# Two attention layers in one kernel: groups written out, causal value products in fp32r passes, and a second engine for splits in the self stage

### What does this kernel compute?

```python
# layer 0: half of the heads look at a 7 x 7 neighbourhood ("na"), half at all 2304 tokens ("self")
x_na = na_attention(qkv_na, rpb)            # 8 heads of 32
x_self = self_attention(qkv_self)           # 8 heads of 32: softmax(q k^T) v, N = 2304
out = jnp.concatenate([x_na, x_self], axis=-1) @ W_proj + b_proj
...
# layer 1: 8 heads of 64 over 2304 tokens = N x T = 48 x 48, causal along T
att = jnp.einsum('bhqd,bhkd->bhqk', q, k) * (1.0 / math.sqrt(hd))
att = att.reshape(B, H, N, T, N, T)
att = att + bias_t + bias_p
causal = jnp.tril(jnp.ones((T, T), dtype=bool))
att = jnp.where(causal[None, None, None, :, None, :], att, -jnp.inf)
att = jax.nn.softmax(att.reshape(B, H, L, L), axis=-1)
y = att @ v
y = y.transpose(0, 2, 1, 3).reshape(B, L, C) @ Wo
...
x = x + _L0_conv_ref(_gn(x), ...)
x = x + _L1_conv_ref(_gn(x), ...)
```

### What was edited?

Four things change together.

1. The hardware loops over groups (and over pairs of heads in na) are written out. The barrier between projection and attention is gone, waits on single semaphores stand in its place, and TensorE no longer waits at the barrier behind an na group and between two self or two causal groups.
2. In the causal stage ScalarE writes the exponential twice, GpSimd subtracts (PLO1) for all 126 key blocks of a group, and the value product is three fp32r passes: high value x high part, low value x high part, high value x low part. Values are split into high and low by ScalarE and VectorE.
3. The order of the causal units is changed, and queries are read back from device memory, as the buffers of QHc and QLc now hold the split exponentials.
4. In the self stage 2 of the 4 key blocks that were not split now are: ScalarE's second write takes both blocks of these steps, and VectorE makes the subtraction, out of SBUF.

The self stage's split, and the causal units:

```diff
-SPLIT = [[True, p % 2 == 0] for p in range(PAIRS)]
-LOWS = sum(map(sum, SPLIT))
-LOW_AT = {}
+BY_POOL = [[True, p % 2 == 0] for p in range(PAIRS)]
+BY_DVE = [[False, p % 4 == 1] for p in range(PAIRS)]
+SPLIT = [[x or y for x, y in zip(*of)] for of in zip(BY_POOL, BY_DVE)]
+LOWS, LOWS_DVE = (sum(map(sum, x)) for x in (BY_POOL, BY_DVE))
+LOW_AT, DVE_AT = {}, {}
...
-CAUSAL_UNITS = list(zip([0, 1] * TG, [0, 0, 1, 1, 2, 2, 3, 3, 4, 4, 5, 5]))
+CAUSAL_UNITS = list(zip([0, 1] * TG, [2, 3, 4, 5, 5, 4, 3, 2, 1, 1, 0, 0]))
```

The barriers and the groups:

```diff
-        def phase_end(eng, n):
+        def phase_end(eng, n, go_on=False):
 
             eng.drain().then_inc(s_bar, 1)
-            hold(eng, s_bar, ENGINES * n)
...
+            if not go_on:
+                hold(eng, s_bar, ENGINES * n)
...
-                with eng.Fori(0, G0) as g:
+                phase_end(eng, next(ends))
+                for g in range(G0):
                     proj("na", b, g)
-                    phase_end(eng, ph + g * 2 + 3)
                     na(b, g)
-                    phase_end(eng, ph + g * 2 + 4)
-                with eng.Fori(0, G0) as g:
+                    phase_end(eng, next(ends), go_on)
+                for g in range(G0):
                     proj("self", b, g)
-                    phase_end(eng, ph + g * 2 + (3 + 2 * G0))
                     selfa(b, g)
-                    phase_end(eng, ph + g * 2 + (4 + 2 * G0))
+                    phase_end(eng, next(ends), go_on and g + 1 < G0)
...
-                with eng.Fori(0, G1) as g:
+                phase_end(eng, next(ends))
+                for g in range(G1):
                     proj("causal", b, g)
-                    phase_end(eng, ph + g * 2 + (5 + 4 * G0))
                     causal(b, g)
-                    phase_end(eng, ph + g * 2 + (6 + 4 * G0))
+                    phase_end(eng, next(ends), go_on and g + 1 < G1)
```

SyncE, queries through device memory:

```diff
+                        if c:
+
+                            hold(sp, c_qd, (b * G1 + g) * (2 * NCH * 16) + 32 * c)
                         for u in range(QSLOTS):
-                            if CAUSAL_UNITS[u][1] == c:
-                                hold(sp, s_lo, gi * (2 * NCH) + 2 * (c + 1))
+                            if CAUSAL_UNITS[u][1] == c - 1:
                                 if u < 2:
                                     max_queries(u)
                                 score_queries(u)
+                        hold(sp, s_lo, gi * (2 * NCH) + 2 * (c + 1))
+                        for i, q in enumerate((QHc, QLc)):
+                            sp.dma_start(q_d[i, :, cols], q[:, cols].bitcast(F32)).then_inc(c_qd, 16)
...
-                src = QHc[D1 * j:D1 * j + D1, c * CH:(c + 1) * CH].bitcast(F32)
-                src = src.rearrange("p (o n) -> p o n", o=1).to_broadcast([D1, NG1, CH])
+                src = bass.AP(q_d.tensor, D1 * j * T + c * CH, [[T, D1], [0, NG1], [1, CH]])
```

TensorE in the self and the causal stage:

```diff
                     if SPLIT[p][k]:
-                        pe.wait_ge(f_lp, u0 * LOWS + (u * LOWS + LOW_AT[p, k] + 1))
+                        if BY_POOL[p][k]:
+                            pe.wait_ge(f_lp, u0 * LOWS + (u * LOWS + LOW_AT[p, k] + 1))
+                        else:
+                            pe.wait_ge(f_ld, u0 * LOWS_DVE + (u * LOWS_DVE + DVE_AT[p, k] + 1))
                         mm(OU[u % 2], VX[:, t, j, :], PHI[:, n % 3, part], start=(t == 0), stop=False)
                         last = mm(OU[u % 2], VX[:, t, j, :], PLO[:, n % 3, part],
                                   start=False, stop=(t == NT - 1))
...
-                    pe.wait_ge(c_ex, n0 + (CREDIT + n - 1))
+                    pe.wait_ge(c_eh, n0 + (CREDIT + n - 1))
...
-                    pe.wait_ge(c_ex, n0 + (CREDIT + n + 1))
-                    o = (n % 3) * 2 * CH + k * CH
-                    last = mm(OU[u % 2], VF[:, t, j, :], Pb[:, o:o + CH], start=(t == 0),
+                    pe.wait_ge(c_lp, gi * TILES1 + (TILE_AT[n] + k + 1))
+                    part = slice(k * CH, (k + 1) * CH)
+                    mm(OU[u % 2], V1[:, t, j, 0:V1W], PHI1[:, n % 3, part], start=(t == 0), stop=False)
+                    mm(OU[u % 2], V1[:, t, j, V1W:2 * V1W], PHI1[:, n % 3, part], start=False, stop=False)
+                    last = mm(OU[u % 2], V1[:, t, j, 0:V1W], PLO1[:, n % 3, part], start=False,
                               stop=(n == LAST1[u] and k == len(tiles) - 1))
                     if k == len(tiles) - 1:
```

ScalarE in the causal stage:

```diff
+                    if n == 0:
+
+                        act.wait_ge(c_qd, (gi + 1) * (2 * NCH * 16))
                     o = (n % 3) * 2 * CH
                     nc.scalar.activation(Pb[:, o:o + w * CH].rearrange("p (k n) -> p k n", k=w),
                                          ST[:, n % 2, 0:w, 0:CH], ACT.Exp).then_inc(c_ex, 1)
+                    nc.scalar.activation(PHI1[:, n % 3, 0:w * CH].rearrange("p (k n) -> p k n", k=w),
+                                         ST[:, n % 2, 0:w, 0:CH], ACT.Exp).then_inc(c_eh, 1)
```

VectorE in the self stage:

```diff
+                def low(n):
+
+                    dve.wait_ge(f_eh, u0 * PAIRS + (CREDIT + n + 1))
+                    part = slice(CH, 2 * CH)
+                    nc.vector.tensor_tensor(PLO[:, n % 3, part], Pb[:, (n % 3) * 2 * CH + CH:(n % 3 + 1) * 2 * CH],
+                                            PHI[:, n % 3, part].bitcast(F32), ALU.subtract).then_inc(f_ld, 1)
+
                 for n in range(UNITS * PAIRS):
-                    for it in beside(n // PAIRS, n % PAIRS):
+                    items = beside(n // PAIRS, n % PAIRS)
+                    for it in items[:1]:
+                        item(*it)
+                    if n and BY_DVE[(n - 1) % PAIRS][1]:
+                        low(n - 1)
+                    for it in items[1:]:
                         item(*it)
```

GpSimd:

```diff
-                    for k in range(sum(SPLIT[n % PAIRS])):
...
+            def causal(b, g):
+                gi = b * G1 + g
+                n0 = gi * NSTEP
+                for n in range(NSTEP):
+                    u, p = STEPS1[n]
+
+                    hold(pool, c_eh, n0 + (CREDIT + n + 1))
+                    for k in range(len(causal_pairs(u)[p])):
+                        o = (n % 3) * 2 * CH + k * CH
+                        nc.gpsimd.tensor_tensor(PLO1[:, n % 3, k * CH:(k + 1) * CH], Pb[:, o:o + CH],
+                                                PHI1[:, n % 3, k * CH:(k + 1) * CH].bitcast(F32), ALU.subtract)\
+                            .then_inc(c_lp, 1)
+
+            run_phases(pool, setup, load, nothing, proj, na, selfa, causal, nothing, nothing)
```

More of the change, by code:

```diff
@@ L103 @@
 PAIRS = NT // 2
-SPLIT = [[True, p % 2 == 0] for p in range(PAIRS)]
-LOWS = sum(map(sum, SPLIT))
-LOW_AT = {}
+BY_POOL = [[True, p % 2 == 0] for p in range(PAIRS)]
[3 more added lines that the diff above has]
+LOW_AT, DVE_AT = {}, {}
 for _p in range(PAIRS):
     for _k in range(2):
-        if SPLIT[_p][_k]:
-            LOW_AT[_p, _k] = len(LOW_AT)
+        for _at, _of in ((LOW_AT, BY_POOL), (DVE_AT, BY_DVE)):
+            if _of[_p][_k]:
+                _at[_p, _k] = len(_at)
 VW = 2 * D0 + 1
@@ L161 @@
 LAST1 = [STEP_AT[u, len(causal_pairs(u)) - 1] for u in range(UNITS1)]
+TILE_AT = [0]
+for _u, _p in STEPS1:
+    TILE_AT.append(TILE_AT[-1] + len(causal_pairs(_u)[_p]))
+TILES1 = TILE_AT[-1]
 def causal_banks(u):
@@ L275, in build @@
         v_d = dram("v_d", (T, P))
+        q_d = dram("q_d", (2, P, T))
         tt_d = dram("tt_d", (8, P, TTW))
@@ L295, in build @@
                      ("QB", [P, QSLOTS, NG1, CH], F32R),
-                     ("QM", [P, 2, NG1, CH], F32R), ("VF", [P, NT, H1, V1W], F32)],
+                     ("QM", [P, 2, NG1, CH], F32R), ("V1", [P, NT, H1, 2 * V1W], F32R)],
                     [("yT", [P, 2, KC, CH], F32), ("res", [P, 2, CH], F32), ("xs", [P, NT, C], F32),
@@ L301, in build @@
         QHc, QLc, KA, KB = o["QHc"], o["QLc"], o["KA"], o["KB"]
-        QA, QB, QM, VF = o["QA"], o["QB"], o["QM"], o["VF"]
+        QA, QB, QM, V1 = o["QA"], o["QB"], o["QM"], o["V1"]
+        PHI1, PLO1 = (x[:, :].rearrange("p (s n) -> p s n", s=3) for x in (QHc, QLc))
         yT, res, xs, sk, gt = o["yT"], o["res"], o["xs"], o["sk"], o["gt"]
@@ L367, in build @@
         s_add = sem("s_add")
+        s_qc = sem("s_qc")
         s_tt = sem("s_tt")
@@ L417, in build @@
         f_lp = sem("f_lp")
+        f_ld = sem("f_ld")
         f_pv = sem("f_pv")
@@ L422, in build @@
         c_cst = sem("c_cst")
+        c_vh = sem("c_vh")
+        c_qd = sem("c_qd")
+        c_eh = sem("c_eh")
+        c_lp = sem("c_lp")
         c_kb = sem("c_kb")
@@ L447, in build @@
         ENGINES = 5
-        PH = 2 + 2 * G0 + 2 * G0 + 2 + 2 * G1 + 2
         SAVES = (3 + KC * NCH // 2) * 16
@@ L456, in hold, with run_phases @@
             eng.sem_inc(s_held, 1)
-        def phase_end(eng, n):
+        def phase_end(eng, n, go_on=False):
             eng.drain().then_inc(s_bar, 1)
-            hold(eng, s_bar, ENGINES * n)
-        def run_phases(eng, setup, load, norm, proj, na, selfa, causal, outp, final):
```

(100 more changed lines are left out.)

### Where does the old version spend its time?

One profiled execution on the slowest core, in us unless ns is written; L12 is line 12 of the kernel. 1 busy time (PEld: TensorE's weight loads), 2 busy tenths in 40 slices (PEclk: granted clock), 3 DMA queues, 4 the chain that ended last, 5 costly groups with the idle time before them and its releaser, 6 DMA issues.

```text
span 4797.6 us, 77269 instructions
## 1 busy us (share of the span) xinstructions
PE 4389.7 (91%) x21728; PEld 3094.7 (65%) x21728; DVE 2602.8 (54%) x6435; ACT 2343.2 (49%) x4021; POOL 1608.8 (34%) x1735
## 2 busy tenths in 40 slices
PE   5898999899989999999979899998999899989899
PEld 3887666566646566666659776665666566666665
DVE  3655677376655353636246557764775563636362
ACT  1665778478722323223236657774777222323232
POOL 1432888388800000000013328883887000000000
PEclk7999999999999999999989999999999999999999
DMA  5331000000043232323242400000000532322322
GB/s 184 73 81 24 24 17 10 17 17 19 7 119 96 60 82 55 82 54 85 78 130 60 95 16 17 19 7 18 18 17 14 137 82 54 85 62 71 73 60 79
DMA packets 174282, 275.79 MB, mean 57 GB/s; under 512 B 21124, under 2 KB 148066, under 8 KB 168490
## 3 DMA queue, kind: packets, MB, share of 16 engines
q1 hardware_dynamic: 171538, 266.29, 21.7%
q10 hardware_dynamic: 2352, 4.72, 0.3%
HBM read 87.91 MB, written 37.66 MB: 26 GB/s over the span
## 4 chain that ended last, share of the span: by engine, by line
PE 76%; issue 7%; DVE 6%; ACT 5%; POOL 3%; DMA 2%; SPq 1%; DVEq 0%; POOLq 0%; ACTq 0%
PE SC L839 39%; PE TP L839 18%; PE OV L839 14%; PE TP L942 3%; POOL QS L1751 2%; DVE cmax L1551 2%; ACT Pb L1295 2%; ACT PHI L1300 2%; DVE cmax L1596 1%; DMA KB<-tvx_d 1%; DVE un L1540 1%; PE TP L1145 1%; DMA res_d<-XN 1%; PE TP L1074 0%; PE SC L1074 0%
## 5 line engine op out<-in xcount | busy, mean ns | idle before, releaser
L1751 POOL TENSOR_TENSOR QS<-Pb,PHI 128x384 fp32r<-128x384 f32 x1344 | 1318.2, 1010 | 446.2 <-ACT PHI L1300 446.0
L1295 ACT ACTIVATE Pb<-SC 128x768 f32<-128x768 f32 x864 | 701.7, 812 | 328.0 <-PE SC L839 314.5
L1326 ACT ACTIVATE Pb<-SC 128x768 f32<-128x768 f32 (+1 forms) x528 | 412.2, 782 | 821.2 <-PE SC L839 819.8
L1699 POOL TENSOR_SCALAR Wg<-Wg 128x512 f32<-128x512 f32 x16 | 23.9, 1492 | 2008.8 <-DVEq L460 1753.8
L839 PE MATMUL SC<-XN,Wg 128*128 128x384 f32 x1536 | 520.5, 502 | 60.2 <-issue 39.5
L1300 ACT ACTIVATE PHI<-SC 128x768 fp32r<-128x768 f32 (+1 forms) x864 | 573.7, 664 | 0.0
L1551 DVE TENSOR_REDUCE cmax<-SC 128x1 f32<-128x512 f32 x732 | 459.4, 628 | 119.7 <-PE SC L839 119.5
L1551 DVE TENSOR_REDUCE cmax<-TP 128x1 f32<-128x512 f32 x708 | 449.5, 635 | 114.0 <-PE TP L839 113.4
L839 PE MATMUL SC<-QS,KST 128*128 128x384 f32 x1728 | 507.0, 375 | 1.8 <-DVE QS L1533 1.8
L839 PEld LDWEIGHTS SC<-XN,Wg 128*128 128x128 f32 x1536 | 301.0, 197 | 272.0 <-issue 81.5
L839 PE MATMUL SC<-KST,QS 96*128 96x512 f32 (+3 forms) x1020 | 435.4, 431 | 42.4 <-DVE cmax L1551 24.3
(11 more groups left out here) (157 smaller groups left out, 7454.6 us busy)
## 6 DMA issues: line engine op xcount, KB each, us to landing
QM<-QHc SPq DMA_DIRECT2D x96, 288.0 KB, 3.3
QB<-QLc SPq DMA_DIRECT2D x96, 288.0 KB, 3.6
res<-res_d SPq DMA_DIRECT2D x96, 192.0 KB, 2.4
KB<-KA SPq DMA_DIRECT2D x96, 192.0 KB, 3.6
QA<-QHc SPq DMA_DIRECT2D x192, 96.0 KB, 3.3
KST<-KH SPq DMA_DIRECT2D x48, 288.0 KB, 4.3
QB<-anx_d SPq DMA_DIRECT2D x96, 144.0 KB, 6.0
Wg<-in_wgrp SPq DMA_DIRECT2D x17, 768.0 KB, 5.2
```

Source lines behind the costliest of these rows:

```text
L1295: nc.scalar.activation(dst.rearrange("p (k n) -> p k n", k=2), ST[:, n % 2, :, 0:CH], ACT.Exp).then_inc(f_ex, 1)
L1326: nc.scalar.activation(Pb[:, o:o + w * CH].rearrange("p (k n) -> p k n", k=w), ST[:, n % 2, 0:w, 0:CH], ACT.Exp).then_inc(c_ex, 1)
L1699: nc.gpsimd.tensor_scalar(q, q, scale, None, ALU.mult).then_inc(s_ws, 1)
L1751: nc.gpsimd.tensor_tensor(PLO[:, n % 3, k * CH:(k + 1) * CH], Pb[:, o:o + CH], PHI[:, n % 3, k * CH:(k + 1) * CH].bitcast(F32), ALU.subtract)\
```

### How long did it take before?

| what | value |
|---|---|
| time, median of 3 runs | 4800.31 us (4800.29 to 4803.26) |
| the profiled execution | 4799.42 us, span 4797.6 us |
| TensorE busy | 4389.7 us (91%), 21728 matmul records |
| VectorE busy | 2602.8 us (54%) |
| ScalarE busy | 2343.2 us (49%) |
| GpSimd busy | 1608.8 us (34%) |
| mean granted TensorE clock | 0.967 of full speed |
| chain that ended last | PE 76%, issue 7%, DVE 6%, ACT 5%, POOL 3%, DMA 2% |

### What was predicted before the run?

TensorE was taken to bound the kernel in the causal and self stages. The terms 120 - 18 + 40 + 75 + 30 gave about 250 us off 4800, so 4550 us, 8 in 10 between 4480 and 4625.

### What happened to the run time?

New time over old: 0.9905, so faster.

| | before | after |
|---|---|---|
| time, median | 4801.78 us (4 runs, 4800.29 to 4804.04) | 4756.9 us (4 runs, 4751.43 to 4761.02) |
| ratio to before | | 0.9905, 95% interval 0.9888 to 0.9923 |
| span of the profiled execution | 4797.6 us | 4759.1 us |
| TensorE busy | 4389.7 us (91%) | 4242.4 us (89%) |
| GpSimd busy | 1608.8 us | 2635.7 us |

The kernel is 45 us faster, 0.9%. TensorE does 147 us less work, yet only 39 us of that reach the span. The starts of the weight scaling on GpSimd, one for each group, show where the time went, by the timelines of both kernels. The four na groups are 8.9, 8.6, 8.9 and 7.6 us shorter. The two self groups that another self group follows are longer, 456.4 for 452.6 us and 455.8 for 454.6. Causal groups inside an image take 222 to 224 us for 227 to 230, and the first of each image takes 233.8 and 234.3 for 226.3 and 225.9.

A forecast was written before the change was run, and what follows sets the result against it.

The forecast's parts named there:

- Causal value products, 120 us less minus 18 for GpSimd: Causal stage: three fp32r passes, 0.53 us for 0.65 per product, save about 120 us; GpSimd binding without maxima takes 18 back.
- Group ends and barriers, 75 us: TensorE runs on at 12 of 16 group ends (5 us each) and 16 barriers go (1 us each): about 75 us.
- A start that loses its slow small units, part of 30 us less: Start of causal groups: no slow start with the smallest units; together with the clock dip estimated at 30 us saved.
- The dip of the clock: After the gaps between groups: the clock's dip goes; together with the slow small-unit start estimated at 30 us saved.
- The self stage, 40 us less: Self stage: two newly split products in each of 96 units save at most 60 us; 40 counted, given GpSimd, ScalarE, VectorE load.
- The way to the other side: Causal stage: GpSimd's split stretches to 1.5 us beside VectorE, blocks wait, 200 us more, 4895 us in all; slower given 0.03.

The follow-up runs named there:

- run 9: Not a run's label: "the products run 9 us shorter" uses a verb, for 139.8 us in the changed kernel against 148.8 with the old unit order.

### Why was the prediction wrong?

The forecast was 4550 us with a range of 4480 to 4625; the kernel took 4756.9, 45 us below the kernel before where 250 were forecast. The main cause is the start of each causal group, where TensorE stands about 10 us waiting for transfers that queue behind two large ones: with those two (the distance rows of 127.5 and 153 KB) issued behind the projection loop and nothing else changed, the kernel took 4674.8 us, 82 less. The second is VectorE's share of the splits in the self stage, which was to gain 40 us and cost 56: with it taken back alone the kernel took 4700.5 us, and with both edits 4618.7.

**Causal value products, 120 us less minus 18 for GpSimd, 13 us a group: right.** The forecast took a product of three fp32r passes as 0.53 us for 0.65. The chain after shows 0.52 to 0.53 us for three passes, GpSimd's split takes 1.016 us, and from the first value product to the next group 139.8 us pass instead of 162.0. Some of these 22 us are maxima that the new order makes ahead; with the units in their old order this part took 148.8 us, 13 us less than before, and the group's end, from the last product to the scaling, is only 0.4 of that.

**Group ends and barriers, 75 us: right in kind, too small for the na and the self groups.** The gap of 5 us between causal groups is 0.11 us now. The na groups, in which apart from that only the loop over pairs of heads was written out, are 7.6 to 8.9 us shorter each (6 were forecast). Without VectorE's splits a self group is 9 to 14 us shorter than before, for 1 to 6 forecast.

**A start that loses its slow small units, part of 30 us less: this step failed, with its sign.** I took the new order as a gain at the start, as a group would no longer begin with units of three key blocks. What a group needs before its first product was not costed. The first two units are now large: 24 pieces of maxima work are made ahead of the first product instead of 12. And the four transfers of distance rows, which are issued first, carry 459 KB instead of 153. They move at some 25 GB/s with one sixteenth of the DMA engines busy. A query store lands behind them after 17.4 us, SyncE waits for it, the key copies go out late, and TensorE stands 9.0 to 11.9 us in a group inside an image, and 17.6 and 19.3 us in the first causal group of the two images, with its clock at 0.50 of full speed at the end. In all, the scaling of the weights to the first product takes 83.5 us for 66.9 in a group inside an image. With the two large transfers later it is 72.4 us, with the old order 61.0. So most of the time that the faster products gained was given back ahead of them, in each of 8 groups. The maxima made ahead are work moved and not added: they make the start longer (30.2 us from the first maximum to the first score for 16.4), and the products run 9 us shorter than in the old order (139.8 for 148.8). The forecast gain of the order did not show: the kernel took 4674.8 us with the two transfers moved back and 4671.1 with the old order, in which no transfer was moved; old order and moved transfers together were not run. The dip of the clock, the other part of the 30 us, did not go either: the mean granted clock is 0.954 for 0.967 before.

The Trainium skill, DMA: Bandwidth & Descriptors, section "Why a DMA increments its semaphore by 16 and not by 1", says that a DMA is spread over the largest number of engines, at most 16, that divides the outermost dimension of both its sides. For 17 rows that is one engine. The trace agrees: the share is 0.06 to 0.07 from 1886 to 1892 us, where 17 of the 19 packets that start have 9216 bytes, a row of the largest transfer, and one of 16 is 0.0625.

**The self stage, 40 us less: this step failed, with its sign.** I took the two products saved in each unit as TensorE's gain of 60 us and took 20 off for GpSimd, ScalarE and a possible delay of VectorE's maxima together; the delay had no price of its own. VectorE was 71% busy. VectorE's subtraction takes 0.55 us by itself, but 1.21 us in the median beside GpSimd, which splits in SBUF 87% of the time; with GpSimd's splits cut to 8 columns it took 0.56. It stands in VectorE's queue between row maxima, TensorE waits for their banks (14.8 us of 200, for 2.6 before, and none for GpSimd), and a unit takes 16.1 us instead of 15.7. The step with its sign right would have asked what stands behind the new instruction in the queue, not how busy the engine is.

The Trainium skill, SBUF — State Buffer, section "Who interferes with whom", states that a VectorE instruction with two inputs in SBUF contends with a GpSimd instruction that reads SBUF, and that the later of the two waits until the other is through. VectorE's side agrees: 0.55 us alone, up to 1.47, that is 0.92 more, less than one split of GpSimd (1.01). GpSimd's side does not show a full wait of 0.55 us for each subtraction: its splits went from 1.010 to 1.033 us in the mean, over 1344 splits 31 us, or 0.16 us for each of the 192 subtractions, while VectorE lost 0.66 in the median. For this pair the measurement decides.

**The way to the other side** (GpSimd's split stretches to 1.5 us in the causal stage) did not come: its longest there was 1.04 us. VectorE reads PSUM in the maxima of that stage, and its subtraction out of SBUF is in the self stage alone.

What remains: without both losses the kernel takes 4618.7 us, 69 above the forecast. The 40 us that VectorE's splits were to bring and the 30 of the start add to 70, but that match is chance. Counted by the starts of the groups, with what follows the last group of a stage, this kernel is 182 us below the one before: 106 in the causal stage, where the terms of the forecast come to 170 (with all of the last 30), 43 in the self stage for 54, and 32 in the na stage for 24. So most of what is missing is in the causal stage. One part of it is seen: in the first causal group of each image TensorE still stands 9.7 and 8.6 us in front of the first maximum, and these two groups are only 2 and 3 us shorter than before, the next two of each image 17 to 19. No run takes the rest apart.

### What carries over to other kernels?

When work is put in another order, cost what must be ready ahead of its first step: which transfers grow, what is queued behind them, and whether an issuing engine waits for one of those. A transfer of a few rows can be slow and block wide ones behind it; moving two such transfers behind the others was worth 82 us here, more than the 45 that the whole change had brought.

Before work moves to an engine with idle time, look at which of its instructions others wait for, and at who else reads the same memory at that moment. An idle share of 29% did not hide 1.2 us in front of a maximum.

### What did the hardware show that I had not expected?

- VectorE's 128x384 subtraction with both inputs in SBUF: 0.55 us alone, 1.21 us in the median and 1.47 at most beside GpSimd's splits; GpSimd's own went from 1.010 to 1.033 us in the mean.
- Transfers of 17 rows moved 25 to 28 GB/s with 0.06 to 0.07 of the DMA engines busy, and a store issued behind them on the same queue landed after 17.4 us, where the median of the query transfers in that stretch was 3.8.
- After TensorE had stood for 10.7 us, 32 passes of the value projection took 5.66 us at a granted clock that had fallen to 0.50, and 3.59 once it was back.
